# Adding the last batch's expert rows to the residual tile ahead of the output projection

## The edit

For the last batch alone, GpSimd weighs the gathered expert rows right after the bias add in the middle of the batch, and adds them to xres (`fold`). VectorE's sum of the projection and xres goes to the output buffer in place of xn, after a wait that this buffer's earlier store is done. The store of batch 15 waits for this sum, and the `combine` after the last batch is gone.

```diff
--- before.py
+++ after.py
@@ -427,7 +427,10 @@
                     write_rows(b + 3, i + (par + 3) // 2, 1 - par)
 
             def store_out(g):
-                sp.wait_ge(s_comb, g + 1)
+                if has_next(g):
+                    sp.wait_ge(s_comb, g + 1)
+                else:
+                    sp.wait_ge(s_res, AHEAD + NB)
                 sp.dma_start(out_v[g], outbuf[g % 2].rearrange("p c d -> p (c d)")).then_inc(s_out[g % 2], 16)
 
             batches(body)
@@ -557,8 +560,27 @@
 
             def add_bias(b):
                 pool.wait_ge(s_xres, 16 * (b + 1))
-                pool.tensor_tensor(xres[:, :, :], xres[:, :, :], bo_s[:, None, :].to_broadcast([P, CH, D]),
-                                   ALU.add).then_inc(s_xb, 1)
+                ins = pool.tensor_tensor(xres[:, :, :], xres[:, :, :], bo_s[:, None, :].to_broadcast([P, CH, D]),
+                                         ALU.add)
+                if has_next(b):
+                    ins.then_inc(s_xb, 1)
+                else:
+                    ins.then_inc(s_half, 1)
+                    fold(b)
+
+            def fold(g):
+
+                pool.wait_ge(s_gath[g % 2], 16 * 2 * CH * (g // 2 + 1))
+                for k in range(2):
+                    rows = gathered[g % 2][:, CH * k:CH * (k + 1), :]
+                    for c in range(CH):
+                        t = CH * g + c
+                        pool.tensor_scalar(rows[:, c, :], rows[:, c, :], (gate1, gate2)[k][:, t:t + 1], 0.0,
+                                           ALU.mult, ALU.add).then_inc(s_weigh, 1)
+                    pool.wait_ge(s_weigh, CH * (2 * g + k + 1))
+                    pool.wait_ge(s_half, g + 1 + k)
+                    pool.tensor_tensor(xres[:, :, :], xres[:, :, :], rows, ALU.add) \
+                        .then_inc((s_half, s_xb)[k], 1)
 
 
             pool.memset(zeros, 0.0).then_inc(s_zset, 1)
@@ -613,7 +635,6 @@
 
             pool.wait_ge(s_const, CONSTANTS)
             batches(body)
-            combine(NB - 1)
 
 
         @block.scalar
@@ -1021,7 +1042,12 @@
                     dve.wait_ge(s_xb, b + 1)
                     if b < MOE1:
                         scattered(b)
-                    dve.tensor_tensor(xn[:, bass.ds(CH * b, CH), :], psV[:, :].rearrange("p (c d) -> p c d", d=D),
+                    total = xn[:, CH * b:CH * (b + 1), :]
+                    if not has_next(b):
+
+                        dve.wait_ge(s_out[b % 2], 16 * (b // 2))
+                        total = outbuf[b % 2]
+                    dve.tensor_tensor(total, psV[:, :].rearrange("p (c d) -> p c d", d=D),
                                       xres[:, :, :], ALU.add).then_inc(s_res, 1)
                 elif kind == "slot_turn":
                     n = PER * (b - MOE0) + t
```

## The computation

```python
def _L0_attn_ref(x, Wqkv, bqkv, Wo, bo):
    ...
    qkv = x @ Wqkv.T + bqkv
    ...
    scores = jnp.einsum('bhqd,bhkd->bhqk', q, k) / scale
    attn = jax.nn.softmax(scores, axis=-1)
    out = jnp.einsum('bhqk,bhkd->bhqd', attn, v)
    ...
    return out @ Wo.T + bo

def _L0_ffn_ref(x, w1, b1, w2, b2, w3, b3, gate_w, gate_b):
    gate_weights = jax.nn.softmax(x @ gate_w + gate_b, axis=-1)
    topk_vals, topk_idx = jax.lax.top_k(gate_weights, TOP_K)
    h = jax.nn.gelu(jnp.einsum('bse,neh->bsnh', x, w1) + b1, approximate=False)
    h = jax.nn.gelu(jnp.einsum('bsnh,nhk->bsnk', h, w2) + b2, approximate=False)
    expert_out = jnp.einsum('bsnh,nhe->bsne', h, w3) + b3
    gathered = jnp.take_along_axis(expert_out, topk_idx[..., None], axis=2)
    return jnp.sum(topk_vals[..., None] * gathered, axis=2)
...
xn = _layernorm(x, axis=-1)
x = x + _L0_attn_ref(xn, ...) + _L0_ffn_ref(xn, ...)
```

## The kernel as it stood

| | |
|---|---|
| time, median of 3 runs | 1214.69 us (1212.25 to 1216.21) |
| profiled execution, its own time | 1216.45 us |
| its span in the trace | 1214.6 us |
| busy: PE, DVE, ACT, POOL | 1108.6, 836.5, 696.9, 511.4 us |
| the chain that ended last | PE 82%, DVE 12%, ACT 2%, POOL 1%, DMA 1% |

### Profiler output for the unedited kernel

One profiled execution on the slowest core, in us unless ns is written; L12 is line 12 of the kernel. 1 busy time (PEld: TensorE's weight loads), 2 busy tenths in 40 slices (PEclk: granted clock), 3 DMA queues, 4 the chain that ended last, 5 costly groups with the idle time before them and its releaser, 6 DMA issues.

```text
span 1214.6 us, 30422 instructions
## 1 busy us (share of the span) xinstructions
PE 1108.6 (91%) x12577; PEld 600.1 (49%) x12578; DVE 836.5 (69%) x1618; ACT 696.9 (57%) x932; POOL 511.4 (42%) x606
## 2 busy tenths in 40 slices
PE   3286898999999999999999999999999999999985
PEld 2131343434446887378854888343444444344332
DVE  5988878898895224922277222979889897898920
ACT  2120566676676445754467444767667676676764
POOL 5702877877722000020000100656667666674421
PEclk9665799999999999999999999999999999999998
DMA  7891245364574775557763774636545364363100
GB/s 261 275 293 56 58 121 166 112 207 139 163 234 115 222 223 182 168 158 224 223 212 94 203 224 154 177 101 181 168 105 183 89 200 150 103 191 93 37 22 10
DMA packets 137242, 191.20 MB, mean 157 GB/s; under 512 B 13536, under 2 KB 107488, under 8 KB 137056
## 3 DMA queue, kind: packets, MB, share of 16 engines
q1 hardware_dynamic: 128912, 172.46, 47.7%
q0 software_dynamic: 8192, 16.79, 4.7%
HBM read 111.87 MB, written 73.92 MB: 153 GB/s over the span
## 4 chain that ended last, share of the span: by engine, by line
PE 82%; DVE 12%; ACT 2%; issue 1%; POOL 1%; DMA 1%; SPq 1%; POOLq 0%; DVEq 0%
PE psV L743 17%; PE psS L717 17%; PE psM L717 12%; PE psS L821 10%; PE psS L831 6%; PE psX L717 6%; PE psS L811 5%; DVE mx L982 5%; DVE xn L974 2%; PE psS L803 1%; PE psV L792 1%; ACT probs L696 1%; PE psM L772 1%; PE psS L784 1%; PE psM L765 1%
## 5 line engine op out<-in xcount | busy, mean ns | idle before, releaser
L696 ACT ACTIVATE probs<-psS 128x1024 f32<-128x1024 f32 x512 | 494.5, 1021 | 182.9 <-PE psS L717 181.5
L982 DVE TENSOR_REDUCE mx<-psM 128x1 f32<-128x512 f32 x688 | 447.7, 683 | 18.8 <-PE psM L717 7.6
L717 PE MATMUL psS<-qstack,kstack 75*32 75x512 bf16 x4096 | 310.1, 381 | 7.7 <-DMA qstack<-max_rows 5.2
L717 PE MATMUL psM<-kstack,qstack 72*32 72x512 bf16 x2752 | 262.4, 394 | 12.6 <-DVE mx L982 12.5
L743 PE MATMUL psV<-probs,v_s 128*32 128x512 f32 x2048 | 269.5, 602 | 0.6 <-ACT probs L696 0.6
L982 DVE TENSOR_REDUCE mx<-psX 128x1 f32<-128x512 f32 x336 | 229.1, 682 | 6.0 <-PE psX L717 1.7
L650 ACT ACTIVATE h<-psS,w_e 128x256 f32<-128x256 f32 x288 | 120.7, 470 | 151.1 <-PE psS L821 149.4
L533 POOL DMA_INDIRECT w_e<-slot_outs,slots x128 | 121.8, 952 | 141.9 <-ACT probs L696 107.5
L717 PEld LDWEIGHTS psM<-kstack,qstack 72*32 72x32 bf16 x2752 | 73.3, 96 | 193.9 <-DVE mx L982 133.2
L717 PEld LDWEIGHTS psS<-qstack,kstack 75*32 75x32 bf16 x4096 | 106.3, 97 | 114.9 <-ACT probs L696 20.4
L1029 DVE COPY xT<-psS 128x256 f32<-128x256 f32 x72 | 30.6, 424 | 169.6 <-PE psS L803 169.6
(11 more groups left out here) (149 smaller groups left out, 863.9 us busy)
## 6 DMA issues: line engine op xcount, KB each, us to landing
w_e<-in_wall SPq DMA_DIRECT2D x72, 578.0 KB, 4.1
stack_rows<-parts SPq DMA_DIRECT2D x84, 384.0 KB
qstack<-stack_rows SPq DMA_DIRECT2D x64, 288.0 KB
kstack<-stack_rows SPq DMA_DIRECT2D x64, 288.0 KB
slot_rows<-h SPq DMA_DIRECT2D x18, 512.0 KB, 9.5
xs<-slot_rows SPq DMA_DIRECT2D x72, 128.0 KB, 3.9
slot_outs<-ys SPq DMA_DIRECT2D x72, 128.0 KB, 4.0
stack_rows<-probs SPq DMA_DIRECT2D x12, 384.0 KB
```

The costliest lines, as they stand in the source:

```text
L696: act.activation(probs[:, u % CH, 2 * half:2 * half + 2, :], psS[:, 2 * half:2 * half + 2, :], ACT.Exp, scale=SCALE).then_inc(s_exp, 1)
L717: mm = pe.matmul(dst[32 * n:32 * (n + 1), :], lhsT[:, 32 * n:32 * (n + 1)], rhs, start=True, stop=True, tile_position=(0, 32 * n))
L982: dve.reduce_max(mx[:, c, col:col + 1], max_banks[(CH * h + c) % 3], AX.X).then_inc(s_mx, 1)
```

## Expected

The prediction took the end of the span to be one chain through VectorE's sum, GpSimd's four operations and the store. Taking GpSimd out gave 1214.69 - 5.65 = 1209.0 us, range 1206.3 to 1211.6.

## Timing with the edit

New time over old: 0.9959, so close to no change.

| | before | after |
|---|---|---|
| time, median of 16 runs | 1215.87 us (1212.25 to 1220.54) | 1210.76 us (1206.75 to 1219.07) |
| ratio, 95% interval | | 0.9959 [0.9941, 0.9977] |
| span of the profiled execution | 1214.6 us | 1208.5 us |

The kernel became 0.41% faster: 5.1 us by the medians, 2.8 to 7.2 us by the interval. The profiled executions differ by 6.1 us.

The account below looks back on a forecast made before the run.

Parts of the forecast that it names:

- What bounds the end: End of the span: VectorE's sum at 1205.77 us, GpSimd's weighing and adding, then the store at 1212.17 form one chain.
- The size: Store after VectorE's last sum: it can start at 1206.5 us in place of 1212.17, 5.65 us less.
- The slack: Behind the last batch's bias add: folded tile ready at about 1181 us, wanted at 1205.77, about 25 us of slack.
- The way to the other side: At 1175 to 1181 us: moved operations slow exponentials or TensorE through shared memory ports, whole gain lost, 1214.7 us; same: 0.10.
- The time: Whole kernel: 1214.69 - 5.65 = 1209.0 us, 0.47% less; chance of faster 0.88.

## Review

### Why the prediction was right

- **What bounds the end.** The prediction held that the last microseconds are one chain, in which GpSimd's weighing and adding of the last batch's expert rows stands between VectorE's sum and the store. Right, and this is the main cause of the gain: 5.3 us of GpSimd's work (two weighings of 1.41 us and two additions of 1.26) and its gaps left that chain. The store followed the sum by 5.71 us before and by 0.03 us after. The kernel took 1215.87 us before and 1210.76 after (ratio 0.9959 [0.9941, 0.9977]).
- **The size.** A gain of 5.65 us was forecast, from the store following VectorE's sum at once. The traces show 5.68 for the gap between the two, and the runs 5.1 by the medians, with 2.8 to 7.2 in the interval. With the weighing alone moved early and both additions left at the end, the last stage (from the end of the projection's matmuls to the end of the span) was 2.89 us shorter than before: the share of the time that was moved, with the handoffs between the engines still in place.
- **The slack.** About 25 us of slack for the moved work were forecast; it was done 24.6 us before VectorE's sum wanted it. What the slack is worth was shown by using it up: with the same work held back until the projection began, VectorE waited for GpSimd and the last stage was 4.46 us longer than in the changed kernel, at a time of 1213.25 us (ratio to before 0.9986 [0.9968, 1.0004]).
- **The way to the other side.** The one danger named was that the moved work slows the exponentials and matmuls beside it through shared memory ports. The traces show no such cost: with the work left out altogether it was 30.15 us from the bias add, behind which that work stands, to the projection, as with it, the last stage was as long (3.24 against 3.23 us), and the four exponentials beside it took 3.77 us with and without it. The Trainium skill, page "SBUF — State Buffer", section "Who interferes with whom", says that TensorE and ScalarE never wait for another engine at its memory ports; the 3.77 us agree. VectorE, which by that page can contend with GpSimd, was idle in that stretch, so nothing here tests that. The timed runs are too wide to add to this: the median without the work was 1.7 us lower than with it, at ratios to before of 0.995 and 0.9951.
- **The time.** 1209.0 us were forecast and 1210.76 measured. Of the 1.8 us, 1.2 come from the base: the three runs before gave 1214.69 us, the sixteen 1215.87. The other 0.5 is the difference between 5.65 and 5.1, well within the interval. The range was taken from the 4 us over which three runs spread; sixteen spread over 8.3 us before and 12.3 after. With a base that was off by 1.2 us and 0.8 us left to the range's upper end, it was in part luck that the time fell inside; the gain owes nothing to that.

### What to carry to other kernels

Where the end of a kernel is a chain of small operations on several engines, ask of each whether it needs the chain's result or only joins it: a term of a sum can be added to an operand that is ready early, on an engine that is idle then, so that the last reader writes the output itself. Here the move was worth the duration and the gaps of the operations that left the chain (5.68 us), since they were done 24.6 us before the reader wanted them; held back until they ended 4.4 us behind the reader's last other input, they cost 4.46 us of it again. GpSimd was busy for 42% of the span, so its totals told nothing of this: only the rows of the last 15 us did.

### What the runs showed of the hardware

TensorE's granted clock in the last matmuls changes from one execution to the next. The output projection's eight matmuls took 1.16 us at the full 2.4 GHz (clock 1.00), 2.08 us at 1.2 GHz (0.50), and 1.85 us in the profiled execution before (0.58 in the mean). The changed kernel gave 1.16 in one profiled execution and 2.08 in another. It was 2.08 with the last batch's expert rows left out, 2.07 with the weighing alone moved, and 1.16 with the moved work held back until the projection. One batch earlier the same matmuls took 1.16 us in all six traces.

What decides between the two clocks is open. In the two executions of the changed kernel the 1.44 us just before the projection have the same row (busy us of PE, PEld, DVE, ACT, POOL; granted clock), first the one with 1.16 us behind it and then the one with 2.08:

```profile
1202.67:1204.11 1.44, 0.66 (x5) 0.42 (x5) 0.04 (x1) 0.60 (x1) 0.00 (x0) 1.00 0.00 0
```

```profile
1204.40:1205.84 1.44, 0.66 (x5) 0.42 (x5) 0.04 (x1) 0.60 (x1) 0.00 (x0) 1.00 0.00 0
```

One trace against one trace thus carries about 0.9 us of chance in this stretch, a sixth of the effect studied here; measured from the end of the projection, this part drops out.
